# Splitting the row maxima of each head group on GpSimd instead of VectorE, with a new order of the items

**Profiler page.** The page is one execution under the profiler, slowest core; times in us unless marked ns, Lnnn a source line. Parts: engine busy times, 40 slices in busy tenths (PEclk is TensorE's granted clock), DMA queues, the critical chain, the costliest instruction groups (busy, mean ns, idle before and its releaser), DMA issues.

```text
span 253.2 us, 7539 instructions; the slowest of 8 cores (249.4 to 253.2 us)
## 1 busy us (share of the span) xinstructions
PE 237.7 (94%) x2122; PEld 143.2 (57%) x2122; DVE 195.0 (77%) x376; ACT 179.8 (71%) x363; POOL 87.8 (35%) x99
## 2 busy tenths in 40 slices
PE   7789999999899999999999999998999999999982
PEld 7656676775475555555566565555555455654541
DVE  5449789787559998987888999887899999892005
ACT  2244368896487886789788887678788788788850
POOL 1199599559941685150301001160403001000110
PEclk9999999999799999999999999999999999999998
DMA  5818839013734542000401000000211001100201
GB/s 116 264 35 175 208 125 217 15 32 106 211 76 87 126 114 57 5 11 5 139 7 21 26 4 21 4 18 5 89 53 31 5 15 23 55 3 16 36 10 41
DMA packets 11658, 16.51 MB, mean 65 GB/s; under 512 B 3124, under 2 KB 8564, under 8 KB 11620
## 3 DMA queue, kind: packets, MB, share of 16 engines
q1 hardware_dynamic: 10648, 14.44, 23.5%
q0 software_dynamic: 528, 1.25, 1.6%
q10 hardware_dynamic: 444, 0.34, 0.7%
HBM read 4.79 MB, written 0.52 MB: 21 GB/s over the span
## 4 chain that ended last, share of the span: by engine, by line
PE 69%; DMA 7%; issue 6%; DVE 6%; POOL 5%; SPq 4%; ACT 2%; ACTq 0%; DVEq 0%; POOLq 0%
PE po L812 22%; PE ps L789 17%; PE ring L684 16%; PE ring L650 4%; DMA cols<-col_consts 4%; PE ps L642 3%; PE ring L660 3%; DVE negmax L1049 2%; DMA q_stack<-strip 2%; SPq L485 2%; PE ring L692 2%; SPq L483 1%; DMA dens<-o_raw 1%; PE ring L642 1%; POOL y L1319 1%
## 5 line engine op out<-in xcount | busy, mean ns | idle before, releaser
L1049 DVE TENSOR_REDUCE negmax<-ring 128x1 f32<-128x512 f32 x256 | 160.7, 683 | 18.2 <-PE ring L684 17.3
L974 ACT ACTIVATE probs<-ps 128x512 f32<-128x512 f32 x256 | 137.5, 598 | 31.6 <-PE ps L789 29.1
L789 PE MATMUL ps<-q_stack,k_stack 64*128 64x256 f32 x512 | 88.0, 312 | 2.6 <-DMA q_stack<-strip 1.4
L684 PE MATMUL ring<-k_stack,q_stack 64*128 64x512 f32 x256 | 85.4, 452 | 0.9 <-issue 0.2
L789 PEld LDWEIGHTS ps<-q_stack,k_stack 64*128 64x128 f32 x512 | 61.0, 186 | 32.9 <-issue 30.5
L812 PE MATMUL po<-probs,vx 128*32 128x256 f32 x768 | 57.6, 391 | 0.3 <-ACT o_raw L946 0.2
L684 PEld LDWEIGHTS ring<-k_stack,q_stack 64*128 64x128 f32 x256 | 39.6, 185 | 23.9 <-issue 21.4
L1251 POOL TENSOR_TENSOR attn<-attn,dens 128x128 f32<-128x128 f32 (+1 forms) x16 | 7.1, 458 | 101.7 <-DMA dens<-strip 80.8
L812 PEld LDWEIGHTS po<-probs,vx 128*32 128x32 f32 x768 | 17.5, 108 | 17.4 <-issue 8.6
L812 PE MATMUL po<-probs,k_split 128*32 128x256 f32 x256 | 19.6, 389 | 0.2
L660 PE MATMUL ring<-wo,attn 128*128 128x256 f32 x32 | 9.1, 404 | 2.4 <-DVE attn L1090 1.8
(11 more groups left out here) (128 smaller groups left out, 218.4 us busy)
## 6 DMA issues: line engine op xcount, KB each, us to landing
k_stack<-k_split SPq DMA_DIRECT2D x12, 256.0 KB, 4.5
k_stack<-k_split_next SPq DMA_DIRECT2D x9, 256.0 KB, 4.3
q_stack<-q_split SPq DMA_DIRECT2D x9, 128.0 KB, 2.1
probs<-ctxT SPq DMA_DIRECT2D x2, 512.0 KB, 7.9
attn<-o_raw SPq DMA_DIRECT2D x15, 64.0 KB, 2.0
q_stack<-q_split POOLq DMA_DIRECT2D x6, 128.0 KB, 2.1
dens<-strip SPq DMA_DIRECT2D x5, 128.0 KB
y<-w_rest SPq DMA_DIRECT2D x2, 256.0 KB, 6.9
```

Of the source, the lines that this page charges most:

```text
L684: mm = nc.tensor.matmul(dst, q_stack[lane, 2 * g + j, at:at + P], k_stack[l][lane, 2 * g + j, BANK * kh:BANK * kh + BANK], start=True, sto ...
L789: mm = nc.tensor.matmul(ps[:, n % SCORE_BANKS, HQ * j:HQ * j + HQ], k_stack[l][lane, 2 * g + j, P * kb:P * kb + P], q_stack[lane, 2 * g + ...
L974: nc.scalar.activation(probs[:, s % PROBS, BANK * i:BANK * i + BANK], ps[:, n % SCORE_BANKS, :], ACT.Exp, scale=SCALE).then_inc(probs_read ...
L1049: nc.vector.tensor_reduce(negmax[:, G % 2, qb, i, j, kh:kh + 1], src, AX.X, ALU.max, negate=True).then_inc(vector_emptied, 1)
```

**Starting point.**

- median of 3 runs: 253.88 us (253.65 to 254.83)
- time of the profiled execution: 254.78 us
- its span, slowest core: 253.2 us (cores 249.4 to 253.2)
- TensorE matmul busy: 237.7 us, 94%
- VectorE busy: 195.0 us, 77%
- ScalarE busy: 179.8 us, 71%
- GpSimd busy: 87.8 us, 35%
- chain that ended last: PE 69%, DMA 7%, issue 6%, DVE 6%, POOL 5%

**Task.**

```python
def layer(x, ctx, l):
    xin = x if l == 0 else layer_norm(x)              # layer 1 norms first
    w = W[l] if l == 0 else ternary(W[l])             # sign with a threshold, times mean |W|
    q, k, v = xin @ wq.T + bq, ctx @ wk.T + bk, ctx @ wv.T + bv
    scores = einsum("qhd,khd->hqk", q, k) / 4         # 16 heads, 512 queries, 1024 keys
    out = softmax(scores) @ v
    y = out @ wo.T + bo + x
    return layer_norm(y) if l == 0 else y             # layer 0 norms last
```

**Patch.** VectorE keeps one reduction per group, the join to full precision. The copy that rounds it to the matmul type, and the subtraction that forms the low part, become two instructions of GpSimd in a new function `split_max`; the second waits for the first. The wait for the bank of the transpose two groups back moves with them. The order strings are new nearly everywhere; 129 steps, the number of maxima tiles in the prologue (21) and the counts of all items but the filler `z` (two before, four after) stay.

```diff
-PROLOGUE = "WVCWlfyzzlsCefltetttssuttutttstItutttttPTfyumtttMfttEAu"
+PROLOGUE = "WCzVzWzlfzylsCefltetttsusttttttsuttuttAttTPyfumtttMfItEtu"
 PATTERN = (
-    "tIbtuaGt baGt utatb bttptauttp APpAbtatAptT btaqgm bat bBtMtpptaq",
...
-    "bpa dbcKa pbap ab pLibapJ Kpba bpadp ba",
+    "tIGbtuta tabt utbtau btattt PAppAbpttTattA bapqgm pbta bBtMGtptaq",
...
+    "pbpa bLpca aiKbp ab pbJa ppKba bpap bdad",
 )
...
@@ -324,6 +324,7 @@
         q_stacked = {(w, c): sem(f"q_stacked{w}{c}") for w in range(UNITS) for c in range(NC)}
         max_cleared = {u: sem(f"max_cleared{u}") for u in range(2, UNITS)}
         max_joined = sem("max_joined")
+        max_high = sem("max_high")
         max_split = sem("max_split")
         max_placed = [sem(f"max_placed{n}") for n in range(2)]
         scores_full = sem("scores_full")
@@ -1021,22 +1022,15 @@
                 nc.vector.tensor_scalar(var[:], mv[:, :, 1], LN_EPS, None, ALU.add).then_inc(var_ready, 1)
                 nc.vector.tensor_scalar(minus_mean[:], mv[:, :, 0], -1.0, None, ALU.mult).then_inc(mean_ready, 1)
 
-            def join_max(G, stage):
+            def join_max(G):
 
                 whole = nm[:, G % 2].rearrange("p q i j -> p (q i) j")
-                high, low = (nm_parts[:, G % 2, :, :, k, :].rearrange("p q i j -> p (q i) j") for k in range(2))
-                if stage == 0:
-                    dve.wait_ge(vector_emptied, BY_VECTOR[max_tiles(G)[-1]] + 1)
-                    if G >= 2:
-
-                        dve.wait_ge(max_split, G - 1)
-                        wait_emptied(dve, ("maxT", G - 2))
-                    halves = negmax[:, G % 2].rearrange("p q i j k -> p (q i) j k")
-                    nc.vector.tensor_reduce(whole, halves, AX.X, ALU.min).then_inc(max_joined, 1)
-                    nc.vector.tensor_reduce(high, halves, AX.X, ALU.min).then_inc(max_joined, 1)
-                else:
-                    dve.wait_ge(max_joined, 2 * (G + 1))
-                    nc.vector.tensor_tensor(low, whole, high.bitcast(F32), ALU.subtract).then_inc(max_split, 1)
+                dve.wait_ge(vector_emptied, BY_VECTOR[max_tiles(G)[-1]] + 1)
+                if G >= 2:
+
+                    dve.wait_ge(max_split, G - 1)
+                halves = negmax[:, G % 2].rearrange("p q i j k -> p (q i) j k")
+                nc.vector.tensor_reduce(whole, halves, AX.X, ALU.min).then_inc(max_joined, 1)
 
             def empty(item):
                 kind, src = item[0], bank_of(item)
@@ -1045,7 +1039,7 @@
                     _, G, j, qb, kh, i = item
                     if item == max_tiles(G)[0] and G >= 2:
 
-                        dve.wait_ge(max_joined, 2 * (G - 1))
+                        dve.wait_ge(max_joined, G - 1)
                     nc.vector.tensor_reduce(negmax[:, G % 2, qb, i, j, kh:kh + 1], src, AX.X, ALU.max,
                                             negate=True).then_inc(vector_emptied, 1)
 
@@ -1152,8 +1146,8 @@
                         low_x()
                     elif item[0] in VECTOR_KINDS:
                         empty(item)
-                    elif item[0] == "join":
-                        join_max(item[1], item[2])
+                    elif item[0] == "join" and item[2] == 0:
+                        join_max(item[1])
                     elif item[0] == "invert":
                         if item[3] is None:
                             invert(item[1], item[2])
@@ -1230,6 +1224,18 @@
                     src = y[:, half]
                 nc.gpsimd.tensor_tensor(r, src, bo[:, l:l + 1, :].to_broadcast([P, QB, D]), ALU.add
                                         ).then_inc(res_ready, 1)
+
+            def split_max(G):
+
+                whole = nm[:, G % 2].rearrange("p q i j -> p (q i) j")
+                high, low = (nm_parts[:, G % 2, :, :, k, :].rearrange("p q i j -> p (q i) j") for k in range(2))
+                pool.wait_ge(max_joined, G + 1)
+                if G >= 2:
+
+                    wait_emptied(pool, ("maxT", G - 2))
+                nc.gpsimd.tensor_copy(high, whole).then_inc(max_high, 1)
+                pool.wait_ge(max_high, G + 1)
+                nc.gpsimd.tensor_tensor(low, whole, high.bitcast(F32), ALU.subtract).then_inc(max_split, 1)
 
             def root(n):
 
@@ -1296,6 +1302,8 @@
                             quantize((K, V, Q).index(item[1]), item[1])
                     elif item[0] == "add_bias":
                         add_bias(item[1])
+                    elif item[0] == "join" and item[2] == 1:
+                        split_max(item[1])
                     elif item[0] == "second_ones":
                         wait_emptied(pool, ("sk", TABLED - 1, KH - 1))
                         wait_emptied(pool, ("sq", TABLED - 1))
```

More of the change, by code:

```diff
@@ L60 @@
 TAIL_VALUES = 2
-PROLOGUE = "WVCWlfyzzlsCefltetttssuttutttstItutttttPTfyumtttMfttEAu"
+PROLOGUE = "WCzVzWzlfzylsCefltetttsusttttttsuttuttAttTPyfumtttMfItEtu"
 PATTERN = (
-    "tIbtuaGt baGt utatb bttptauttp APpAbtatAptT btaqgm bat bBtMtpptaq",
[L66 to L79, removed]
-    "bpa dbcKa pbap ab pLibapJ Kpba bpadp ba",
+    "tIGbtuta tabt utbtau btattt PAppAbpttTattA bapqgm pbta bBtMGtptaq",
+    "tbappc btat atkbtk Ltabtt kbPtapTpBHttm bappt MatbkBHt ab",
+    "tppttIbUa LUtpbtac tpbtatkkk ktbtPapt bha ttJaittbpppT matbp taMUb",
+    "Btttptbap btttKacptd batp pUatb PMtbTtpa DbatDm paLbtttL btpapt",
+    "tab btptact pbtEMtdta btPai ippbatp TtbaRoo mSbt2a Lapttb3ttp",
+    "attbpp NRtbatM bttatScp23 bap batTtppPN LpttbtamXp xxab4pZ attbqq",
+    "ttbap bY5tatptcwppt ab tMwtabtpt aPbwtt JbaipmKt bta pttwwaTtb",
+    "wtbtatpp tbattpc abttwwt aLbttp Pdtbatpt batmp tbpa tbTttMatppt",
+    "abtp atbtLptc ab btttaPi pbat iaTpptMmbot abt taoS2b3pp",
+    "batN ttptapbtdt atb taPpS2c3Rtb tappbNLTt btZapptpx xXabtM4mt tbapLqq",
+    "RYhab5 bttttap apcb btttTpa tipJbPattM btppmat tbap btttap",
+    "tbatDp bttaKp tcDabt ptbatp tbPTtapt btapmdL battp abtt",
+    "pMttba btptacp tbtatp btLiap PtTbatp bttJaMmp tbtap ttatbp",
+    "ttKbapO bttap cdtabt tpbaLP ootbaTt pbttamp btat pttabpp",
+    "tba ttbpatptMcLt ba bttpTPaM apb Jbpma bapp abi",
+    "pbpa bLpca aiKbp ab pbJa ppKba bpap bdad",
 )
```

**Outcome.** The kernel now needs 0.73% less time.

| | before | after |
|---|---|---|
| median of 20 runs | 255.21 us | 253.74 us |
| time against time, with 95% interval | 1 | 0.9927 (0.9907 to 0.9946) |
| span of the profiled execution, slowest core | 253.2 us | 252.1 us |
| spans of the eight cores | 249.4 to 253.2 us | 248.1 to 252.1 us |

A forecast was written before the change was run, and what follows sets the result against it. TensorE was taken to bound the kernel: 253.9 us less 1.2 us of its idle time filled by a freer VectorE gave 252.7, leaned to 252.5 us for regrouped tiles running closer; range 250.5 to 254.8 us.

The forecast's parts named there:

- TensorE bounds the middle: Long middle, where the change acts: TensorE bounds the kernel, busy 19.53 and 19.46 us of every 20.
- A freer VectorE gives back a quarter of TensorE's idle time, 1.2 us: Ten middle stretches: TensorE idles about 0.5 us each; VectorE, rid of 6.4 us, gives back perhaps a quarter, 1.2 us.
- almost no slack: Long middle: VectorE, busy 18.77 and 19.42 us of every 20, has almost no slack.
- The regrouped tiles can run closer: Regrouped tiles can run closer in pairs, so the forecast leans from 252.7 to 252.5 us.
- The later split is mostly hidden: Split on GpSimd, once per group: ends 0.2 to 0.5 us later, mostly hidden by slack in the chain behind it.
- GpSimd works in order, so a split behind a divide comes late: Rival, 255.3 us, slower by over 0.5% given 0.21: TensorE waits a microsecond or more at first scores of several groups.
- The start moves by 0.5 us either way, the tail stays: New prologue with more filler moves the start 0.5 us either way; the tail from 238 us stays.

**Why the prediction came out in its range, and which steps missed.**

**The main cause.** The gain needs both parts of the change, the new order and the split on GpSimd. The new order with the split left on VectorE, done right behind the join, ran at 0.9961 (0.9937 to 0.9984) of the time before; the whole change at 0.9927 (0.9907 to 0.9946). So the order gives about half of the gain by the ratios, and about a third by the spans of all cores at full clock (250.0 us before, 249.4 us with the order, 248.0 us with the whole change). The rest came only when the split left VectorE, and only in the new order: moved to GpSimd in the old order, it brought the kernel to 1.0665 of the time. What the rest comes from is not separated. It may be the time that VectorE is rid of, or that the low part no longer needs a place in VectorE's queue. With 32 small reductions put back on VectorE, which made it busier by 2.15 of the 4.55 us it had been rid of, the changed kernel still ran at 0.9924 (0.9884 to 0.9965). At full clock that is 248.5 us, 0.5 us above the changed kernel. So the freed time is not the whole gain, since the order gave its part without it, but a cost of up to about 1 us for the work put back stays possible.

**Time and direction: right.** I had forecast 252.5 us against 253.88, a ratio of 0.9946, in a range of 250.5 to 254.8 us; measured were 253.74 us and 0.9927. The forecast gain was three quarters of the measured one. That the sum came so near is partly luck: its two terms erred in opposite directions, as the next points show.

**"TensorE bounds the middle": right.** On the core with nearly full clock in both traces (1.000 before, 0.993 after) the span went from 250.8 to 248.1 us, and TensorE's matmuls without fillers from 228.1 to 225.2 us. Fillers and idle time together were 22.7 us before and 22.9 us after, so the difference of the spans is all in the matmuls.

**"A freer VectorE gives back a quarter of TensorE's idle time, 1.2 us": too large, and its cause not confirmed.** This was the main term of my sum. From 24 to 220 us TensorE's idle time fell from 5.4 to 4.8 us in the mean of the eight cores (the same stretch of time, so not exactly the same work). That is 0.6 us, half of the term. With the new order and the split left on VectorE it did not fall (5.6 us), and with the 32 reductions put back it stayed down (4.6 us). The new start took more than this back: on the core above, fillers and idle time of the first 24 us went from 11.1 to 12.7 us. I had also misread the saving. The two rows of 3.9 and 2.5 us add up to 6.4 us, but VectorE's busy time fell by only 4.55 us (195.06 to 190.51 us on that core), because short instructions overlap there. And I had read VectorE at 18.8 and 19.4 us of 20 as "almost no slack"; 2.15 us more in the whole span cost nothing that can be seen.

**"The regrouped tiles can run closer": named, at 0.2 us, and undersized.** This is the term that missed. The same matmuls covered 2.9 us less time. With the new order and the split on VectorE they covered 225.6 to 226.2 us, so most of this belongs to the order. The new prologue alone had 0.9 us of it (227.2 us) and gained nothing by it. In time, the order with the split left on VectorE was worth 1.0 us (0.4 to 1.6 us by the interval of its ratio), where I had put 0.2 us. The Trainium skill (Trainium Kernel Development and Optimization, section Performance Expectations) warns that matmul busy time is a bad metric for the distance to the roofline, because matmuls are pipelined; the trace agrees: 512 matmuls of 308 ns mean and 256 of 445 ns make 272 us of durations, and they cover 170 us. Short waits and missed overlap lie inside "busy", and 97% busy was no sign that the order had nothing left to give. Whether the new order overlaps more or waits less between them was not tested. In the two strings, neighbouring first- and second-pass items that use the same half of the array's rows went from 92 to 84, which alone shows nothing of their time. This stays open.

**"The later split is mostly hidden": right for the changed kernel, and only because of its order.** I had put the two GpSimd instructions at 0.2 to 0.4 us each; they take 192 and 203 ns. On the slowest cores TensorE's wait for the low part was 1.0 us in all, against 0.4 us before, while its wait for the DMA of the maxima fell from 1.4 to 0.4 us.

**"GpSimd works in order, so a split behind a divide comes late": right as a mechanism, avoided by the change.** It was my rival, at 255.3 us. In the old order it costs far more than that: TensorE waited 8.7 us at a single transpose, because the split stood behind a divide that waited 7.1 us for its DMA and behind nine us of quantizing. Reordering only GpSimd's queue brought the ratio to 1.0249. The queue blocks in both directions: GpSimd also stood for 3.1 us at a split whose maxima were not joined yet, with a root behind it that TensorE then waited 3.5 us for.

**Why the split should leave VectorE at all.** In the new order with a tile of maxima (683 ns) between join and low part in most groups, VectorE delivered late: TensorE waited 2.9 us, five times, and the ratio was 1.007 (1.003 to 1.0111). With join and split together it was 0.9961. On GpSimd the low part needs no slot among VectorE's tiles. On single cores with nearly full clock this was worth the step from 249.8 to 248.1 us, and on all cores, at full clock, that from 249.4 to 248.0 us. In the ratios the two intervals overlap a little, so the size of this part is not settled.

**"The start moves by 0.5 us either way, the tail stays": the tail right, the start not contradicted.** The new prologue alone ran at 1.0031 (0.9996 to 1.0067), that is 0.8 us slower, with an interval from 0.1 us faster to 1.7 us slower. The waits of the tail are the same to the tenth: 1.8 us for the last division and 0.7 us for the last copy, in both kernels.

**What to carry to other kernels.**

Before counting on an idle engine, list what stands ahead of the moved instruction in its queue and what would stand behind it: 0.4 us of work moved to an engine that is 35% busy cost 6.7% until every queue was laid out anew. Test a claim that an engine's time matters by putting dummy work back on it, and read from the trace how much came back: here 32 reductions of 162 ns, 5.2 us of durations, made VectorE busier by only 2.15 us, less than half of what the change had taken away. Do not add up the durations of short instructions as if they were saved time. Where matmuls overlap, compare the time that the same matmuls cover before and after a change of order, not the idle time between them.

**What the runs showed of the hardware.**

**The clock of TensorE mostly decides which core is slowest, and in both traces looked at a short wait came before its dip.** Over 152 readings (8 cores, 19 runs of the changed kernel) a straight line through span against granted clock gives 248.0 us + 1.57 us for every 0.01 of clock that is missing. It is not the clock alone: in the trace before, one core took 252.1 us at 0.999 and another 249.5 us at 0.994. On the slowest core before, TensorE had waited 1.04 us for the DMA of the maxima; stretches of that core, the granted clock third from the end:

```profile
63.00:64.00 1.00, 0.82 (x9) 0.18 (x1) 0.62 (x2) 0.77 (x2) 0.81 (x2) 1.00 0.35 117
64.00:65.00 1.00, 0.14 (x2) 0.17 (x3) 0.61 (x1) 0.00 (x0) 1.00 (x1) 1.00 0.35 110
65.00:66.00 1.00, 1.00 (x10) 0.60 (x14) 0.44 (x1) 0.52 (x2) 1.00 (x2) 1.00 1.02 334
66.00:67.00 1.00, 1.00 (x14) 0.63 (x6) 0.85 (x2) 0.56 (x2) 1.00 (x2) 0.85 1.14 374
67.00:68.00 1.00, 1.00 (x11) 0.24 (x9) 0.96 (x2) 0.94 (x2) 1.00 (x1) 0.50 1.01 258
68.00:70.00 2.00, 2.00 (x12) 1.29 (x9) 0.72 (x2) 0.92 (x3) 1.45 (x2) 0.50 0.50 123
```

On the slowest core after, it was a 0.70 us wait for the low part:

```profile
86.00:88.00 2.00, 1.30 (x15) 0.67 (x16) 0.69 (x1) 1.12 (x3) 1.85 (x5) 0.95 0.54 117
88.00:90.00 2.00, 2.00 (x18) 1.13 (x14) 1.22 (x3) 1.51 (x3) 2.00 (x2) 0.50 0.11 37
90.00:92.00 2.00, 2.00 (x18) 0.70 (x10) 1.26 (x3) 0.75 (x2) 0.02 (x1) 0.50 0.11 37
92.00:94.00 2.00, 2.00 (x17) 1.46 (x17) 0.89 (x2) 0.44 (x2) 0.00 (x0) 0.50 0.03 8
```

In both the clock is at half, 1.2 instead of 2.4 GHz, for some microseconds after the wait, though TensorE is fully busy by then. The Trainium skill (TensorE: Matmul & The Clock Gate, Part 1) says that a monitor of the engine's busyness gates the clock between just these two levels; the two rows of waits agree, though that a wait of this size brings the dip each time was not tested, and other cores had such waits with a clock of 1.00.

**Short VectorE instructions in a row overlap.** With the split gone from VectorE, the next tile of maxima began 0.07 us after the start of the join, a 0.16 us instruction. With two more reductions of about 0.16 us behind the join it began 0.23 us after.

**A small instruction costs GpSimd little more than VectorE.** On 8 columns the subtraction took 203 ns (median) on GpSimd and 164 ns on VectorE, the rounding copy 192 ns against 159 ns for the reduction it replaced. Of the 16 subtractions on VectorE the longest took 923 ns, which lifts their mean to 246 ns; on GpSimd none took over 207 ns. On 512 columns the same kind of subtraction took 1284 ns against 688 ns in the kernel before. The Trainium skill (GPSIMD Engine Reference, section 4.1, Engine selection) puts two-input operations at about twice VectorE's time; the wide rows agree with 1.9, the narrow ones, at 1.2 by the medians, do not.
